# Issuing the operand stacks of the attention scores in two pieces, with the softmax sums between them

## What was changed

The job `stacks` becomes two: `query stacks`, where the whole job was, and `key stacks`, behind `sums`. The waits of the job stay with the first. In the very first stacks (step -3), the keys go with the queries as before.

```diff
-SP_ORDER = ["stacks", "sums", "parts", "rows", "reciprocals"]
+SP_ORDER = ["query stacks", "sums", "key stacks", "parts", "rows", "reciprocals"]
...
-                if job == "stacks" and n.has(3):
-
-                    reach_all(sp, n,
-                              (parts_out, PARTS_OUT, 4, 0),
-                              (stacks_in, STACKS, 3, 0),
-                              (st_ps, 16, 0, 0))
+                if job in ("query stacks", "key stacks") and n.has(3):
+
+                    if job == "query stacks":
+                        reach_all(sp, n,
+                                  (parts_out, PARTS_OUT, 4, 0),
+                                  (stacks_in, STACKS, 3, 0),
+                                  (st_ps, 16, 0, 0))
                     halves = [(0, H, stacks_in)] if n.c > -3 else [(0, H // 2, early_in), (H // 2, H, stacks_in)]
                     for low, high, done in halves:
-                        q_rows = q_dram[n.ring(3, 2), :, :, low:high].rearrange("s d h t -> (s d) (h t)")
-                        sp.dma_start(qs[ROW0:KMAX, n.ring(3, 4), low:high],
-                                     q_rows.unsqueeze(1).broadcast_to((PARTS * D, PARTS, (high - low) * T))
-                                     ).then_inc(done, 16)
-                        k_rows = k_dram[n.ring(3, 2), :, :, low:high].rearrange("d s h t -> (d s) (h t)")
-                        for a in range(PARTS):
-                            sp.dma_start(ks[ROW0 + a * PARTS * D:ROW0 + (a + 1) * PARTS * D, n.ring(3, 4), low:high],
-                                         k_rows).then_inc(done, 16)
+                        if job == "query stacks":
+                            q_rows = q_dram[n.ring(3, 2), :, :, low:high].rearrange("s d h t -> (s d) (h t)")
+                            sp.dma_start(qs[ROW0:KMAX, n.ring(3, 4), low:high],
+                                         q_rows.unsqueeze(1).broadcast_to((PARTS * D, PARTS, (high - low) * T))
+                                         ).then_inc(done, 16)
+                        if job == ("key stacks" if n.c > -3 else "query stacks"):
+                            k_rows = k_dram[n.ring(3, 2), :, :, low:high].rearrange("d s h t -> (d s) (h t)")
+                            for a in range(PARTS):
+                                sp.dma_start(ks[ROW0 + a * PARTS * D:ROW0 + (a + 1) * PARTS * D, n.ring(3, 4), low:high],
+                                             k_rows).then_inc(done, 16)
```

## The program it belongs to

```python
x = x + attn_a(layernorm(x))    # rotary embedding on q and k, softmax(q k^T / sqrt(8)) v, output product
x = x + ffn(layernorm(x))       # one 128x128 product with a low-rank addition
x = x + attn_b(layernorm(x))    # ternary weights with scales, no rotary embedding
x = x + ffn(layernorm(x))
```

## Baseline

| | |
|---|---|
| time, median of 3 runs (lowest to highest) | 995.7 us (994.26 to 1001.94) |
| profiled execution, its time and its span | 995.66 us, 993.9 us |
| granted clock of TensorE, share of full speed | 0.988 |
| busy: PE, DVE, ACT, POOL | 97%, 85%, 83%, 68% |
| DMA, mean over the span | 151 GB/s |
| chain that ended last: PE, DMA, SP queue, DVE | 78%, 9%, 6%, 3% |
| SP queue waited for the copy of o_sb (L105) | 8.6 us in 22 waits |
| SP queue waited for the reciprocal (L395) | 53.3 us in 41 waits |
| DVE's reciprocal waited for the sums' DMA | 16.7 us in 25 waits |
| TensorE's scores waited for mrow's DMA (loads, products) | 3.8 us in 7, 3.5 us in 8 waits |

### Its profile

One profiled execution on the slowest core, in us unless ns is written; L12 is line 12 of the kernel. 1 busy time (PEld: TensorE's weight loads), 2 busy tenths in 40 slices (PEclk: granted clock), 3 DMA queues, 4 the chain that ended last, 5 costly groups with the idle time before them and its releaser, 6 DMA issues.

```text
span 993.9 us, 31064 instructions
## 1 busy us (share of the span) xinstructions
PE 962.6 (97%) x9716; PEld 647.5 (65%) x9716; DVE 845.3 (85%) x1901; ACT 824.6 (83%) x1795; POOL 677.6 (68%) x949
## 2 busy tenths in 40 slices
PE   5899999999999999999999999999999999999996
PEld 3666666666666666666666666666666666666654
DVE  6888898998899898888888888888888888888865
ACT  4388888888888888888888888888888888888773
POOL 4768888888888888986565655655655665665343
PEclk7999999999999999999999999999999999999998
DMA  5754565565565555556556556556555655655511
GB/s 157 201 168 132 147 172 149 156 164 153 143 169 158 153 153 166 148 147 168 147 156 169 151 140 171 147 147 173 148 150 164 166 146 152 170 155 130 149 48 43
DMA packets 144855, 149.74 MB, mean 151 GB/s; under 512 B 26346, under 2 KB 126954, under 8 KB 135578
## 3 DMA queue, kind: packets, MB, share of 16 engines
q1 hardware_dynamic: 144770, 148.68, 54.7%
HBM read 112.00 MB, written 34.60 MB: 148 GB/s over the span
## 4 chain that ended last, share of the span: by engine, by line
PE 78%; DMA 9%; SPq 6%; DVE 3%; issue 2%; ACT 1%; POOL 0%; POOLq 0%; DVEq 0%; ACTq 0%
PE ps_st L821 22%; PE ps_pv L851 21%; PE ps_mx L838 19%; DMA rs<-o_sb 4%; PE ps_small L922 3%; PE ps_small L888 3%; PE ps_small L914 2%; PE ps_small L908 2%; PE ps_small L891 2%; DVE mx L687 2%; SPq L368 2%; PE ps_small L877 1%; DMA qs<-mrow 1%; PE ps_small L898 1%; DMA ks<-k_dram 1%
## 5 line engine op out<-in xcount | busy, mean ns | idle before, releaser
L687 DVE TENSOR_REDUCE mx<-ps_mx 128x2 f32<-128x512 f32 x1024 | 669.7, 683 | 104.1 <-PE ps_mx L838 96.4
L561 ACT ACTIVATE pt<-ps_st 128x512 f32<-128x512 f32 x1024 | 580.2, 596 | 122.6 <-PE ps_st L821 115.8
L821 PE MATMUL ps_st<-qs,ks 102*128 102x256 bf16 x2048 | 392.2, 273 | 7.3 <-DMA qs<-mrow 3.5
L838 PE MATMUL ps_mx<-ks,qs 100*128 100x256 bf16 x2048 | 393.1, 273 | 5.5 <-DVE mx L687 3.3
L851 PE MATMUL ps_pv<-pt,vpad 128*32 128x256 f32 x4096 | 274.1, 385 | 0.5 <-ACT pt L561 0.5
L821 PEld LDWEIGHTS ps_st<-qs,ks 102*128 102x128 bf16 x2048 | 172.0, 97 | 149.1 <-issue 81.3
L838 PEld LDWEIGHTS ps_mx<-ks,qs 100*128 100x128 bf16 x2048 | 187.5, 98 | 54.7 <-DVE mx L687 21.1
L851 PEld LDWEIGHTS ps_pv<-pt,vpad 128*32 128x32 f32 x4096 | 106.8, 109 | 98.6 <-issue 36.7
L490 POOL TENSOR_TENSOR x1b<-x,pack_rows 128x256 f32<-128x256 f32 x64 | 46.6, 729 | 175.8 <-DVE x L733 145.3
L464 POOL TENSOR_TENSOR ctxw<-o_sb,rb 128x512 f32<-128x512 f32 x62 | 79.3, 1279 | 12.9 <-DMA rb<-scale_dram 12.8
L440 POOL TENSOR_TENSOR part<-rest,part 128x512 bf16<-128x512 f32 x62 | 71.8, 1158 | 4.9
(11 more groups left out here) (96 smaller groups left out, 1005.0 us busy)
## 6 DMA issues: line engine op xcount, KB each, us to landing
qs<-q_dram SPq DMA_DIRECT2D x63, 576.0 KB
ks<-k_dram SPq DMA_DIRECT2D x189, 192.0 KB
rb<-scale_dram SPq DMA_DIRECT2D x124, 128.0 KB
q_dram<-part SPq DMA_DIRECT2D x64, 192.0 KB
k_dram<-part SPq DMA_DIRECT2D x192, 64.0 KB
xa<-in_x SPq DMA_DIRECT2D x16, 256.0 KB, 2.9
xr<-in_x SPq DMA_DIRECT2D x16, 256.0 KB, 3.9
mid<-x SPq DMA_DIRECT2D x16, 256.0 KB, 5.4
```

Source lines behind the costliest of these rows:

```text
L561: nc.scalar.activation(pt[:, u, h % 4], ps_st[:, ST_BANK[h]], ACT.Exp, scale=float(D) ** -0.5).then_inc(exp_ok, 1)
L687: nc.vector.tensor_reduce(mx[:, n.ring(2, 2), :, h], ps_mx[:, h % 2], AX, ALU.max, negate=True).then_inc(mx_ok, 1)
L821: last = mm(ps_st[:, ST_BANK[h], s], ks[0:KALL, r, h, s * 128:s * 128 + 128], qs[0:KALL, r, h, :], start=True, stop=True)
L838: last = mm(ps_mx[:, h % 2, i], qs[0:KMAX, r, h, i * 128:i * 128 + 128], ks[0:KMAX, r, h, :], start=True, stop=True)
```

## On the chip

Run time went up by 1.8%.

The changed kernel takes 1016.31 us (median of 4 runs, 1013.78 to 1019.87), the one before 997.41 us beside it (994.26 to 1001.94): ratio 1.0178, 95% interval 1.014 to 1.0217. The profiled execution took 1014.77 us, its span is 1013.0 us, the granted clock 0.988 as before. The bytes, the instructions and TensorE's busy time are the same; TensorE's share of the chain is not.

A forecast was written before the change was run, and what follows sets the result against it. TensorE was taken to bound most steps, with the SP queue's loop through the sums nearly as long. 995.7 - 3 (that loop) + 9 (stall for mrow) gave about 1002 us, 8 times in 10 between 989 and 1020.

The forecast's parts named there:

- TensorE's step is the floor: Score products on TensorE: one turn starts 14.56 us after the one before, so hardly more than 3 us can be won.
- The sums can't start before o_sb is copied: SP queue: sums move forward by only 0.2 to 0.5 us; parts and mrow go out about 1 us later.
- mrow lands 3.40 us after its issue: Odd step: mrow, issued at 514.63, lands at 518.0, before the key-major scores want it at 518.55; about 1 us later, 519.0.
- About 0.45 us of stall in the odd steps only: Key-major scores wait for mrow: 31 x 0.45, 14 us at the most, counted as 9; even steps have more room.
- The discount from 14 to 9 us: Stall for mrow in odd steps: part is absorbed in rounds where the queue was late anyway, so 9 us count.
- The cap of 14 us: Stall for mrow: 31 x 0.45 us in the odd steps, 14 us at the most.
- About 3 us come back from the loop of the sums: SP queue's loop through sums, reciprocals and stacks, 14.86 us, stops binding: 0.3 us a step in some 10 steps.
- The way to the other side: Sums land much earlier, reciprocals and query stacks run ahead, mrow stays in its slack: 3 to 6 us back, about 991 us.
- The likeliest case: Whole kernel: time within 1% of the kernel before, chance 0.50.

## Afterwards

### Why it became slower, and where the prediction was right and wrong

The main cause: putting the keys' loads behind the sums makes `mrow`, two rows of the score operand, arrive after TensorE wants them, and so closes a loop through the queue that is longer than TensorE's step. (The sums are the loads that gather the row sums out of `o_sb`, the copy of the product with v; the queue waits for that copy.) In one odd step of the changed kernel, one of those that also store a result, the loop measures 15.16 us where TensorE's own step is 14.56 us; the mean step rose from 14.58 to 14.88 us, the score products' waits for mrow from 3.5 to 25.1 us, the time from 997.4 to 1016.3 us. With mrow's load issued by ScalarE, and so out of the queue, the changed kernel took 998.8 us and the one before with the same 998.1 us: within the noise all of the loss goes through mrow. The loss also needs the keys' bytes: with a sixteenth of them both orders take the same time, 989.4 and 988.7 us.

- *TensorE's step is the floor, so there is little to win.* Right. With a sixteenth of the key bytes, both orders have a chain that is 89% and 94% TensorE, and lie only some 0.6% below the kernel before.
- *The sums can't start before o_sb is copied, so they gain a fraction of a microsecond, and what follows them is later by about one.* Right in kind. The queue waits for the copy in 60 steps, 65.8 us in total, instead of in 22, with 8.6 us. From the sums' first issue to mrow's it became 0.67 us longer in one odd step (6.13 to 6.80), as the issues that write out the parts of q and k got shorter, and 1.30 us in an even one (4.98 to 6.28). In such an odd step mrow went out 10.64 us after the step's first score before the change and 11.25 us after it now: 0.61 us later, where about 1 was forecast.
- *mrow lands 3.40 us after its issue.* This is the step that failed. I took the landing from the kernel before, unchanged. But the keys' 576 KB now stand between the sums and the parts, nearer to mrow in the same queue, and mrow lands in 3.86 us. The chain of the kernel before has 3.12 to 3.40 us there, that of the changed kernel 2.35 to 4.37 us with a median of 3.81, that of the changed kernel with a sixteenth of the key bytes 2.34 us. The Trainium skill, "DMA: Bandwidth & Descriptors", section "Queues, rings and completion order", says that each DMA engine takes its descriptors in ring order and that the increment of a semaphore lands only after the engine's earlier writes. The three landings agree with that: the more bytes are just ahead, the later the signal.
- *About 0.45 us of stall in the odd steps only, 9 us in all, 14 at the most.* Mis-sized by half: the loss is 18.9 us. In the odd step the loop exceeds TensorE's step by 0.60 us. That this is near 0.45 is in part luck: the later issue was put 0.4 us too high and the longer landing, 0.46 us, at nothing. The discount from 14 to 9 us, for rounds in which the queue was late anyway, is not seen. Nor are even steps free: of the 33 landings of mrow on the changed kernel's chain from 100 to 940 us 9 belong to even steps, as the one of 3.84 us at 510.90, though that step was only 0.03 us over. The cap of 14 us rested on odd steps alone.
- *About 3 us come back from the loop of the sums.* Not seen. The reciprocal's wait for the sums, 16.7 us, did vanish, but the reciprocals' way to DRAM got slower (73.6 to 105.7 us of waiting), as the keys' data now stand nearer in front of it: with a sixteenth of the key bytes the wait is 73.8 us. Without mrow's loop the changed kernel is not faster than the one before with the same edit.
- *The way to the other side, that mrow stays in its slack,* needed the landing to stay and the sums to start far earlier; neither came.

The likeliest case, a change within 1%, was wrong: measured are 1.8%, and the 1016.3 us lie near the upper end of the range of 989 to 1020 us.

What stays open: how the 0.60 us of the odd step divide between issuing and landing. The two terms seen, 0.67 us more from the sums' first issue to mrow's and about 0.46 us more of landing, are each near the excess; no run changed one and left the other. Taking the bytes out left the later issuing in place and cost nothing, but shortened every landing. Three added small loads, behind the sums in the old order, cost 2.1%, but made the queue's own round the longest loop. Three other orders of the jobs on the queue (mrow ahead of the keys or of the parts in the changed kernel, and ahead of the parts in the kernel before) each replaced the loop by another (1009 to 1017 us).

### What to carry to other kernels

In a queue that issues in order, a transfer moved behind a wait is charged to everything after that wait. Look for the load behind it whose reader comes first on the critical engine, and add up the whole loop from that reader back to the wait, with the landing as it will be behind the bytes that then stand in front. Time in which the queue would only have waited is free issuing time; giving it up saves nothing. If a small urgent load must not stand behind bulk ones, give it to the queue of the engine that makes its data, and compare with a control that has the same edit. Here that took the change's loss away but gained nothing over the kernel before (998.8 us against 995.2 us beside it).

### What the runs showed of the hardware that was not expected

Folding three loads of 192 KB into one load with an outer repetition of 3 cut the issuing from 1.3 to 0.75 us, but the small load behind it then landed after 7.62 us in place of 3.86 us, the issues in between took up to twice as long (3.82 us in place of 1.90), and the kernel took 1476.6 us. TensorE, left waiting, was also granted a mean clock of 0.843 in place of 0.988: in one step it was all but idle from 523.4 to 528.8 us, and from there to 532.0 us the granted clock was 0.50, the lower of its two levels (1.2 GHz). How a copy is written as dimensions can matter more than how many issues it takes.
